# A graph network on one core: the gate bias of the convolution stage moves to VectorE, and wide products precede the first flip

**Profile.** The page is one execution under the profiler, slowest core; times in us unless marked ns, Lnnn a source line. Parts: engine busy times, 40 slices in busy tenths (PEclk is TensorE's granted clock), DMA queues, the critical chain, the costliest instruction groups (busy, mean ns, idle before and its releaser), DMA issues. The chain is left out here.

```text
span 3219.5 us, 31830 instructions
## 1 busy us (share of the span) xinstructions
PE 1499.0 (47%) x6317; PEld 1042.3 (32%) x6317; DVE 1464.0 (45%) x3679; ACT 506.6 (16%) x1358; POOL 1982.1 (62%) x2103
## 2 busy tenths in 40 slices
PE   5537776358993644476766500000572000044770
PEld 4215554347992322233343200000331000034660
DVE  4546666461125355455533443443644444457223
ACT  3002221122224411011122100000310000023220
POOL 1777777605551177777766777776477777740761
PEclk8767887558996676556565555555755555575895
DMA  6666666416435366666655666665466666630436
GB/s 202 220 234 215 208 223 207 149 39 198 146 116 172 115 233 215 217 217 215 217 165 186 208 210 210 209 205 172 128 210 210 209 206 205 211 110 33 143 117 189
DMA packets 234374, 586.95 MB, mean 182 GB/s; under 512 B 54312, under 2 KB 123720, under 8 KB 234312
## 3 DMA queue, kind: packets, MB, share of 16 engines
q0 software_dynamic: 97856, 265.95, 28.3%
q1 hardware_dynamic: 136456, 320.33, 26.6%
HBM read 321.96 MB, written 264.15 MB: 182 GB/s over the span
## 5 line engine op out<-in xcount | busy, mean ns | idle before, releaser
L692 DVE SCALAR_TENSOR_TENSOR walk_state<-walk_state,walk_mark,walk_ring 128x256 f32<-128x256 f32 x1664 | 805.6, 484 | 967.1 <-DMA walk_ring<-a,walk_idx 600.6
L665 POOL DMA_INDIRECT walk_ring<-a,walk_idx x832 | 793.8, 954 | 294.9 <-issue 178.5
L665 POOL DMA_INDIRECT walk_ring<-h,walk_idx x416 | 406.0, 976 | 250.2 <-DVE walk_state L702 123.8
L665 POOL DMA_INDIRECT walk_ring<-support,walk_idx x416 | 405.9, 976 | 188.6 <-issue 96.0
L745 PE MATMUL bank<-ident,walk_state 128*128 128x128 f32 x8 | 2.8, 448 | 792.2 <-DVE walk_state L692 792.2
L745 PEld LDWEIGHTS bank<-ident,walk_state 128*128 128x128 f32 x8 | 1.2, 204 | 794.7 <-DVE walk_state L692 794.0
L1770 PE MATMUL bank<-experts_cols,experts_up_w 128*128 128x128 f32 x1496 | 196.3, 283 | 18.3 <-SPq L1735 10.2
L1770 PEld LDWEIGHTS bank<-experts_cols,experts_up_w 128*128 128x128 f32 x1496 | 184.5, 199 | 20.9 <-issue 18.7
L1787 PE MATMUL bank<-experts_down_w,experts_hidden 128*128 128x256 f32 x736 | 182.1, 385 | 0.0
L1828 DVE TENSOR_TENSOR experts_result<-bank,experts_down_b 128x256 f32<-128x256 f32 x120 | 51.0, 425 | 288.4 <-PE bank L1787 288.4
L1712 POOL DMA_INDIRECT expert_out<-experts_result,experts_idx x120 | 118.1, 984 | 92.9 <-DVE experts_result L1828 68.1
(11 more groups left out here) (403 smaller groups left out, 2662.5 us busy)
## 6 DMA issues: line engine op xcount, KB each, us to landing
state<-walk_state SPq DMA_DIRECT2D x128, 896.0 KB
state<-walk_state SPq DMA_DIRECT2D x128, 768.0 KB
walk_ring<-a,walk_idx POOLq DMA_INDIRECT x832, 2.7
walk_mix_cols<-z_cols SPq DMA_DIRECT2D x20, 640.0 KB, 6.2
experts_up_w<-in_L_ffn_w SPq DMA_DIRECT2D x18, 512.0 KB, 8.2
experts_down_w<-in_L_ffn_w SPq DMA_DIRECT2D x18, 512.0 KB, 4.7
walk_ring<-support,walk_idx POOLq DMA_INDIRECT x416, 2.8
walk_ring<-h,walk_idx POOLq DMA_INDIRECT x416, 2.8
```

Of the source, the lines that this page charges most:

```text
L665: pool.indirect_dma_start(ring[:, j, :], None, table[:, :], bass.IndirectOffsetOnAxis(idx[:, h, j:j + 1], 0)).then_inc(arrived[j], 16)
L692: vec.scalar_tensor_tensor(out=state[:, j, :], in0=state[:, (j - 1) % RING, :], scalar=mark[:, h, j:j + 1], in1=ring[:, j, :], op0=join, o ...
```

**Starting point.**

- median of three runs: 3218.6 us (3215.93 to 3221.95)
- the profiled execution: its own time / its span: 3221.16 us / 3219.5 us
- TensorE busy over the span: 47%
- GpSimd busy over the span: 62%
- VectorE busy over the span: 45%
- first instruction of the changed stage's queue (gate weights): 615.40 us
- first flip of the changed stage: 628.92 us
- copy of the scores to the logits, start: 677.09 us
- first instruction of the routing stage: 678.40 us

**Computes.**

```python
def _layernorm(x, axis=-1, eps=1e-05):
    m = jnp.mean(x, axis=axis, keepdims=True)
    v = jnp.var(x, axis=axis, keepdims=True)
    return (x - m) / jnp.sqrt(v + eps)

def _L0_ffn_ref(x, gate_w, gate_b, w1, b1, w2, b2, gamma, beta):
    ...
    gate_logits = x @ gate_w + gate_b
    topk_vals, topk_idx = jax.lax.top_k(gate_logits, K)
    ...
xn = _layernorm(x, axis=-1)
x = x + _L0_gnn_ref(xn, ...) + _L0_mix_ref(xn[None], ...)[0]
x = x + _L0_ffn_ref(_layernorm(x, axis=-1)[None], L0_ffn_gate_w, L0_ffn_gate_b, ...)[0]
```

**Patch.** The bias is loaded into all 128 partitions instead of one, the product with the ones goes away, and VectorE adds the bias when it takes the scores of all tiles out of PSUM. VectorE waits for the two small loads at the start of the stage. Ahead of its first wait TensorE multiplies 32 times a 128x128 by a 128x512 operand, both 32-bit buffers read as bf16, into bank 7, which this stage doesn't read.

```diff
-    def __init__(self, c, name, sb, z, gate, experts, gate_bias=None):
-        self.c, self.z, self.gate, self.gate_bias, self.X = c, z, gate, gate_bias, experts
+    def __init__(self, c, name, sb, z, gate, experts):
+        self.c, self.z, self.gate, self.X = c, z, gate, experts
...
     def score(self, pe, t):
         pe.wait_ge(self.cols_ready, t + 1)
         out = self.out[:, t * self.X:t * self.X + self.X]
-        more = self.gate_bias is not None
         for k in range(KD):
             last = pe.matmul(out, self.cols[:, t % 2, k, :], self.gate[:, k, :], start=(k == 0),
-                             stop=(k == KD - 1 and not more))
-        if more:
-            last = pe.matmul(out, self.c.ones[0:1, :], self.gate_bias[:, :], start=False, stop=True)
+                             stop=(k == KD - 1))
         last.then_inc(self.gated, 1)
...
+    def take_with_bias(self, vec, logits, bias):
+        vec.wait_ge(self.gated, NT)
+        vec.tensor_tensor(logits[:, :, :], self.by_tile(),
+                          bias[:, :].unsqueeze(1).to_broadcast([P, NT, self.X]), ALU.add)
+
+
+WARM = 32
...
-        gate_bias = sb("gate_bias", [1, 16])
+        gate_bias = sb("gate_bias", [P, 16])
...
-            sp.dma_start(gate_bias[:, :], one_row(d["L0_ffn_gate_b"])).then_inc(w_in, 16)
+            sp.dma_start(gate_bias[:, :], all_rows(d["L0_ffn_gate_b"])).then_inc(w_in, 16)
...
         def _(pe):
+            for n in range(WARM):
+                pe.matmul(c.bank[7][:, :], c.ident[:, 0:P // 2].bitcast(BF16), c.keep[:, 0:256].bitcast(BF16),
+                          start=True, stop=True)
             pe.wait_ge(w_in, 2 * 16)
...
-            scores.take(act, logits)
...
         def _(vec):
+            vec.wait_ge(w_in, 2 * 16)
             for g in range(G):
...
             norm.scales_of(vec, G - 1)
+            scores.take_with_bias(vec, logits, gate_bias)
```

More of the change, by code:

```diff
@@ L1331, in score, with by_tile @@
         out = self.out[:, t * self.X:t * self.X + self.X]
-        more = self.gate_bias is not None
         for k in range(KD):
             last = pe.matmul(out, self.cols[:, t % 2, k, :], self.gate[:, k, :], start=(k == 0),
-                             stop=(k == KD - 1 and not more))
-        if more:
-            last = pe.matmul(out, self.c.ones[0:1, :], self.gate_bias[:, :], start=False, stop=True)
+                             stop=(k == KD - 1))
         last.then_inc(self.gated, 1)
+    def by_tile(self):
+        return self.out[:, 0:NT * self.X].rearrange("p (t e) -> p t e", t=NT)
     def take(self, act, logits):
         act.wait_ge(self.gated, NT)
-        act.copy(logits[:, :, :], self.out[:, 0:NT * self.X].rearrange("p (t e) -> p t e", t=NT))
+        act.copy(logits[:, :, :], self.by_tile())
+    def take_with_bias(self, vec, logits, bias):
[3 more added lines that the diff above has]
+WARM = 32
 def convolve0(c, logits):
@@ L1352, in convolve0 @@
         gate = sb("gate", [P, KD, 16])
-        gate_bias = sb("gate_bias", [1, 16])
+        gate_bias = sb("gate_bias", [P, 16])
         z = sb("z", [P, NT, D])
-        scores = Scores(c, "conv0", sb, z, gate, 16, gate_bias)
+        scores = Scores(c, "conv0", sb, z, gate, 16)
         norm = RowNorm(c, sb, "conv0")
```

**Outcome.** Run time went down by 0.5%.

The changed kernel takes 3202.97 us (median of five runs, 3200.69 to 3203.78) against 3218.6 us: 15.6 us less. The ratio of its runs to those of the kernel before is 0.995, with a 95% interval of 0.9936 to 0.9965, which is 11.3 to 20.6 us of 3218.6. The time lies inside the range of the prediction.

What follows compares the result with a forecast made beforehand. TensorE was taken to bound the convolution stage: 3218.6 us minus 13.5 for bias products plus about 0.9 for waits that come to light gave 3206.0 us, range 3200 to 3213.

Steps and rivals of the forecast that it cites:

- What bounds the stage: Convolution stage: TensorE sets the pace, busy 9.93 of 10 us at 1.2 GHz; two bias products in each of 25 tiles go.
- The price of a bias product: TensorE's flip and score stream: 0.54 us a tile from bias load to next flip's load, so 25 tiles save 13.5 us.
- The waits that come to light: Convolution stage, once the bias products are gone: newly exposed waits give back about 0.9 us.
- The gathers as no limit: GpSimd in the convolution stage: gathers issued 1.25 us apart need 6.25 us a group, against about 7 us for the remaining chain.
- The wide products: 32 added TensorE products of 512 columns before the first flip: clock likely rises but soon falls back; gain 0 to 2 us.
- The feared delay of up to 1.5 us: Start of the convolution stage: the 32 added products, starting some 13 us ahead, may delay the first flip by this much.
- The estimate of 14.6 us: Time of the 32 added products at the low clock, from routing's 50 products of 128 columns at 0.89 ns a column.

**Why the prediction was right, and which terms were off.**

**What bounds the stage: right.** The prediction said that TensorE sets the pace of the convolution stage at 1.2 GHz and that the two instructions of the bias product in each of 25 tiles lie on the path. This is the main cause of the 15.6 us. With the bias moved to VectorE and no wide products, the kernel took 3202.02 us against 3217.03 us of the kernel before beside it (ratio 0.9946, 0.9929 to 0.9963). With VectorE adding the bias and the old product kept on TensorE, its result unread, it took 3216.11 us (0.9995, 0.9985 to 1.0005), and from the first flip to the taking of the scores passed 48.17 us, as in the kernel before.

**The price of a bias product: too small.** The prediction took 0.54 us a tile, from the bias load's start to the next flip's load, and so 13.5 us. A tile went from 1.82 to 1.17 us, which is 0.65 us, and 25 x 0.65 = 16.2 us. The load's own slot isn't the whole price: from flip to score the loads went from 0.27 to 0.46 us apart (+0.19), from the score to the next load in line from 1.01 to 0.71 us (-0.30), and the slot of 0.54 us left; 0.19 - 0.30 - 0.54 = -0.65. The period of a steady loop, from one instruction to the same one a tile later, shows what a part costs; the distance to the next instruction leaves out how its neighbours move when it goes.

That the product reads a single row of weights made it hardly cheaper to load: 308 ns mean for the load of one row, 329 ns for the score's loads of 128 rows. The Trainium skill, "TensorE: Matmul & The Clock Gate", section "LDWEIGHTS (loading the stationary operand)", says that it is the columns that set the time of a weight load and not the rows; these two means, 6% apart, agree.

**The waits that come to light: put at half of what they were.** The prediction put 0.9 us for them. Over five groups 25 x 0.65 = 16.2 us left TensorE, and the stretch became 14.45 us shorter, so 1.8 us came back. They stand at the group borders, where a group's first flip now waits for ScalarE's normalised rows; a group went from 9.61 to 6.76 us, 2.85 us less, where five tiles lost 3.25. In the changed kernel ScalarE copies the columns of a group's last tile, takes the root for the next group and normalises its first tile, and 1.4 us after that copy the flip begins (655.58 to 656.99 us for the last group). In the kernel before, TensorE was still at the score and bias of the old group in that time. The two errors, 2.7 us too little removed and 0.9 us too little given back, partly cancel.

**The gathers as no limit: nearly right, with nothing to spare.** The prediction compared the issuing of the gathers, 6.25 us a group, with about 7 us for the rest of the work. The groups came at 6.76 us, and the last one 6.85 us after the one before it. Its moments are done at 655.55 us, just as ScalarE comes free for them, since an addition had waited 2.23 us for its gather:

```profile
652.35 0.42 DVE L1417 TENSOR_TENSOR x_acc<-x_acc,conv_agg 128x256 f32<-128x256 f32 x1 [2.23 <-DMA conv_agg<-state,end_idx]
...
655.21 0.37 ACT L1326 COPY conv_z_cols<-bank 128x256 f32<-128x256 f32 x1 [0.80 <-PE bank L270]
655.38 0.17 DVE L316 SCALAR_TENSOR_TENSOR conv_conv_var<-conv_conv_moment 128x5 f32<-128x5 f32 x1
655.58 0.30 ACT L322 ACTIVATE conv_conv_std<-conv_conv_var,eps 128x5 f32<-128x5 f32 x1
```

With the bias on VectorE and no wide products, one group took 7.16 instead of 6.75 us behind such a gather, so the late one cost 0.4 us there. The prediction went by when gathers are issued, and the stage waits for when they land: the one above was issued at 647.46 us and waited for until 652.35. Why it took that long stays open; the store of the normalised rows, issued at 647.01 us, was under way, but no run moved it.

**The wide products: 0 of the 0 to 2 us.** Put alone ahead of the kernel before, they gave 3217.62 us against 3217.03 us (1.0003, 0.9994 to 1.0013). They raised the clock, as forecast, but in the changed kernel they end 4.8 us ahead of the first flip, and the clock falls as it begins: its four loads take 0.72 us, as in the kernel before. With 56 of them the clock is up under the first group, whose first four loads take 0.57 us and which takes 6.20 instead of 6.75 us; the kernel took 3201.97 us, the same as with none, since the clock falls again within that group's last scores and later groups wait for ScalarE's rows and for gathers. The feared delay of up to 1.5 us didn't come: from the stage's first load to the first flip passed 13.40 us, against 13.52.

The estimate of 14.6 us for them at the low clock, from 50 products of 128 columns, was near: the loads of the first of them start 0.43 us apart, so 32 would take 13.7 us by estimate from that spacing. At the high clock 23 loads took 4.85 us, 0.21 us each. The Trainium skill, "TensorE: Matmul & The Clock Gate", section "Wait — 56ns, not 53.3ns?", gives 426.7 and 215.7 ns for 512 columns at the two levels; the rows agree.

**The sum.** 3206.0 us was forecast and 3202.97 us measured. Of the 15.6 us, 14.5 are shown inside the stage. The rest, 1.1 us, is less than the spread of the kernel before (3215.79 to 3221.95 us). The two profiled spans differ by 18.2 us, and what exceeds the stage lies in stages that the change doesn't touch. From the first instruction of routing to the end of the span passed 2541.1 us in the kernel before and 2536.3 in the changed one; in the four other profiles it is 2533.5 to 2540.0 us, lowest in the one that keeps the product on TensorE. The spread has no order that follows the change, and its cause stays open.

**What to carry to other kernels.**

Where an engine runs a stream without gaps, price a small instruction by the change of the loop's period and not by its own duration: here a product with one row of weights cost 0.65 us a tile, over a third of the tile's 1.82 us, and one 0.57 us addition on VectorE, in place of ScalarE's 0.49 us copy, replaced all 25 of them. Before adding work that raises the clock, ask whether the clock is still up when the real work comes, whether that work keeps it up, and whether another engine is just behind. Here 32 wide products ended too early, and 56 met the other two limits: the clock fell under the stream, and the next groups waited for rows.

**What the runs showed of the hardware that was not expected.**

- The clock of TensorE falls while it is fully busy. With 56 wide products the stream of flips and scores begins at 1.00, and in the window from 632 to 633 us it shows 0.59 with 1.00 us of 1.00 busy, then 0.50. In the kernel before, the same kind of stream stayed at 0.50 for 48 us, as in the row below. How busy the row says that TensorE is doesn't tell the clock that it gets.

```profile
650.00:660.00 10.00, 9.96 (x43) 0.50 0.19 66
```

- The clock outlasts the work: it was 1.00 in 629.0 to 629.5 us, 4 us after the last wide product, with TensorE idle since 625.1 us.
- The rise doesn't come at a fixed place: in the changed kernel the row shows 0.87 in the half microsecond after 619.5, 3 us after the first wide product began at 616.5 us; with the same products alone in the kernel before they began at 613.3 and the window from 618.5 to 619.0 still shows 0.56, so over 5 us passed there.
- The addition of the bias out of PSUM, 128x400 elements, took 0.57 us on VectorE; the plain copy of the same elements took ScalarE 0.49 us.
